# Mixture-of-experts block: three experts' token lists in the projection, seven lists per step after it, and expert weights in two halves from ScalarE's queue

**Profiler page.** How to read it: one execution, slowest core, us unless ns; L and a number is a source line. 1 busy time by engine, 2 the same in 40 slices (tenths; PEclk the granted TensorE clock), 3 DMA queues, 4 the chain that set the end, 5 groups by cost and what they waited for, 6 DMA issues and landing times. The chain is left out here.

```text
span 1833.9 us, 30100 instructions
## 1 busy us (share of the span) xinstructions
PE 1659.8 (91%) x11237; PEld 1473.5 (80%) x11238; DVE 1070.9 (58%) x2362; ACT 871.6 (48%) x1886; POOL 608.0 (33%) x826
## 2 busy tenths in 40 slices
PE   6899999999999999999999997996877797979797
PEld 3798998989999989999989996775655586857585
DVE  6577777677777677677677667476322322414231
ACT  4465565656556556556556555253322222313221
POOL 4123232233232232322323332354444534425211
PEclk9899999999999999999999998897888898989899
DMA  6010010010010100100100002773545525242422
GB/s 237 1 45 9 6 44 9 9 42 9 17 36 6 33 21 9 38 13 9 44 6 9 16 9 72 252 168 74 132 127 134 131 35 135 38 126 35 137 35 40
DMA packets 68317, 107.70 MB, mean 59 GB/s; under 512 B 20864, under 2 KB 43280, under 8 KB 68160
## 3 DMA queue, kind: packets, MB, share of 16 engines
q1 hardware_dynamic: 50368, 59.84, 11.7%
q0 software_dynamic: 17248, 45.79, 10.6%
q10 hardware_dynamic: 576, 0.40, 0.1%
HBM read 82.55 MB, written 23.45 MB: 58 GB/s over the span
## 5 line engine op out<-in xcount | busy, mean ns | idle before, releaser
L1714 PE MATMUL ps_h<-w,x_rowsT 128*128 128x512 f32 x1152 | 280.0, 401 | 1.4 <-DVE x_rowsT L1661 1.4
L1250 DVE TENSOR_TENSOR pT_l<-ps_ring,pT_h 125x448 fp32r<-125x448 f32 x384 | 237.8, 619 | 64.6 <-ACT pT_h L1137 64.0
L1084 POOL TENSOR_TENSOR prob<-ipa_exp,rsum 112x8 f32<-112x8 f32 x128 | 26.0, 203 | 725.8 <-DVE rsum L1283 725.8
L1714 PEld LDWEIGHTS ps_h<-w,x_rowsT 128*128 128x128 f32 x1152 | 215.9, 190 | 52.7 <-DVE x_rowsT L1661 1.8
L1393 PE MATMUL ps_ring<-ident,prob 112*125 112x112 f32 x1536 | 230.0, 273 | 2.2 <-DVE pT_l L1250 1.0
L1088 POOL TENSOR_SCALAR prob<-prob,rsum 112x746 f32<-112x746 f32 x256 | 228.1, 904 | 0.0
L1169 ACT ACTIVATE prob<-ps_s,nmax 112x746 f32<-112x746 f32 x256 | 226.3, 886 | 0.0
L1393 PEld LDWEIGHTS ps_ring<-ident,prob 112*125 112x125 f32 x1536 | 209.3, 190 | 6.2 <-issue 3.2
L1137 ACT CAST pT_h<-ps_ring 125x448 fp32r<-125x448 f32 x384 | 207.0, 540 | 10.4 <-PE ps_ring L1393 1.9
L1411 PE MATMUL ps_ring<-pT_h,V 125*128 125x224 f32 x768 | 182.2, 282 | 26.9 <-DVE pT_l L1250 25.8
L1371 PE MATMUL ps_ring<-ctxT_h,weights 128*128 128x376 f32 x768 | 205.2, 348 | 1.3 <-DVE ctxT_l L1232 1.3
(11 more groups left out here) (206 smaller groups left out, 3155.4 us busy)
## 6 DMA issues: line engine op xcount, KB each, us to landing
stage<-in_L_ffn_c_fc POOLq DMA_DIRECT2D x6, 3072.0 KB, 13.2
stage<-in_L_ffn_c_proj POOLq DMA_DIRECT2D x6, 1536.0 KB, 16.4
oT_scratch<-oT SPq DMA_DIRECT2D x64, 112.0 KB, 2.3
weights<-oT_scratch SPq DMA_DIRECT2D x8, 896.0 KB, 6.2
stage<-in_L_ffn_c_fc SPq DMA_DIRECT2D x2, 3072.0 KB, 16.7
ctx_flat<-in_ctx SPq DMA_DIRECT2D x16, 375.0 KB
x_flat<-in_x SPq DMA_DIRECT2D x8, 448.0 KB, 13.3
x_ring<-in_x SPq DMA_DIRECT2D x8, 448.0 KB, 9.1
```

The costliest lines, as they stand in the source:

```text
L1250: last = nc.vector.tensor_tensor(pT[1][at], ps[0:KC, 0:4 * TQ].rearrange("p (c n) -> p c n", c=4), pT[0][at].bitcast(F32), ALU.subtract)
L1714: mm = nc.tensor.matmul(ps_h[:, j], xT[:, a, c], W1[buf][:, m, c, j * 512:(j + 1) * 512], start=(n == 0), stop=(n == 3 * XC - 1))
```

**Old kernel.**

| what | value |
|---|---|
| median of 3 runs | 1838.64 us (1838.26 to 1841.4) |
| the profiled execution's own time | 1835.65 us |
| its span from first to last instruction | 1833.9 us |
| TensorE busy in the span | 1659.8 us (91%) |
| VectorE, ScalarE, GpSimd busy | 1070.9, 871.6, 608.0 us |
| indirect DMAs that write lists, L428 | x128, 1141 ns each on GpSimd |
| expert stage, 1279 to 1834 us: TensorE busy, granted clock | 457.48 of 555 us, 0.92 |
| ScalarE, VectorE, GpSimd busy in that stage | 148.88, 155.43, 208.16 us |

**Computes.**

```python
x = x + cross_attention(layernorm(x), ctx_768, ...)      # 8 x 224 tokens of 512
# then the mixture of experts, on xf = layernorm(x):
scores = softmax(xf @ w_gate)                            # 8 experts
weights, idx = top_k(scores, 2)
h = einsum('ecd,edf->ecf', exp_x, c_fc)                  # exp_x: each expert's tokens; 512 -> 1536
a, g = split(h, 2, axis=-1)
exp_out = einsum('ecf,efd->ecd', silu(a) * g, c_proj)    # 768 -> 512
out[t] = sum over the token's two experts of weight * exp_out
return x + out
```

**Modification.** Three experts' lists, not two, are written in the projection for the first 12 tiles. The other 84 lists are written seven per step, in the first two steps of experts 0 to 5, three before the add and four behind it. The loads of expert weights leave GpSimd's queue: ScalarE issues them in its own hardware queue, half of the pieces once the first three are split and the other half once all six are. ScalarE's loop over pairs of experts is written out.

```diff
+FIRST = 3
+PER_STEP = 7
...
+def expert_half(dram, stage, e, i):
+
+    fc, proj = expert_weights(dram, stage, e)
+    half = PIECES // 2
+    if i == 0:
+        return ((fc[0][:, 0:half], fc[1][:, 0:half]),)
+    return ((fc[0][:, half:], fc[1][:, half:]), proj)
...
-            sp.wait_ge(listed, 16 * (2 * NT - LATE))
+            sp.wait_ge(listed, 16 * (FIRST * (NT - LATE) + LATE))
...
-                    for e in range(1 if T >= NT - LATE else 2):
+                    for e in range(1 if T >= NT - LATE else FIRST):
...
-        w_loaded = [sem(f"{k}_loaded") for k in ("c_fc", "c_proj")]
+        w_loaded = [sem(f"half{i}_loaded") for i in range(2)]
...
-                    sp.wait_ge(listed, e * (16 * NT) + LATE * 16)
+                    sp.wait_ge(listed, e * (16 * 2 * PER_STEP) + LATE * 16)
...
+            rest = [(T, 2) for T in range(NT - LATE, NT)] + [(T, e) for e in range(FIRST, E) for T in range(NT)]
+
+            def list_more(e, k, i, j):
+
+                at = (2 * e + k) * PER_STEP
+                for T, of in rest[at + i:at + j]:
+                    list_tokens(nc, dram, const, T, of).then_inc(listed, 16)
+
             def body(g, e, k):
                 pool.wait_ge(x_turned, g + 2)
                 pool.sem_inc(passed, 1)
                 gather(g + 2)
+                if k is not None:
+                    list_more(e, k, 0, 3)
                 if not (isinstance(g, int) and g == 0):
                     add(g - 1)
-                if k is not None and e + 2 < E:
-                    for T in range(k * NT // 2, (k + 1) * NT // 2):
-                        list_tokens(nc, dram, const, T, e + 2).then_inc(listed, 16)
-                    if k == 1:
-                        pool.wait_ge(w_ready, (e + 1) * PIECES)
-                        for i in range(2):
-                            pool.dma_start(*expert_weights(dram, stage, e + 2)[i]).then_inc(w_loaded[i], 16)
+                if k is not None:
+                    list_more(e, k, 3, PER_STEP)
...
-                    elif c in (0, FC_PIECES):
-                        act.wait_ge(w_loaded[c // FC_PIECES], e * 16 - 16)
+                    elif c == 0:
+                        act.wait_ge(w_loaded[0], e * 16 - 16)
+                    elif c == PIECES // 2:
+                        act.wait_ge(w_loaded[1], e * 32 - 32)
...
                 if k is not None and not is_last(e):
-                    weights_high(e + 1, 1 - buf, range(k * PIECES // 2, (k + 1) * PIECES // 2))
-
-            each_step(act, body)
+                    half = PIECES // 2
+                    weights_high(e + 1, 1 - buf, range(k * half, (k + 1) * half))
+                    act.wait_ge(w_ready, e * PIECES + (k + 1) * half)
+                    if e + 2 < E:
+                        for dst, src in expert_half(dram, stage, e + 2, k):
+                            act.dma_start(dst, src).then_inc(w_loaded[k], 16)
+
+            body(0, None, 0, 0, 0)
+            body(0, 0, 1, 0, 1)
+            n = steps_of(act, 0)
+            with act.Fori(2, n) as j:
+                body(0, 0, j, 0, None)
+            for e in range(1, E):
+                steps(act, e, e % 2, body)
             G = all_steps(act)
             out(G - 1)
```

**Outcome.** The edit cost 0.71% of the run time.

| | median | range | against before |
|---|---|---|---|
| before | 1838.26 us | 1833.96 to 1841.4 (5 runs, the 3 of the table above among them) | |
| after the change | 1851.29 us | 1847.82 to 1852.87 (5 runs) | ratio 1.0071, 95% interval 1.0052 to 1.009 |

The change made the kernel slower, by 0.7% or about 13 us. The forecast was 1766 us. The profiled span grew from 1833.9 to 1846.0 us.

The account below looks back on a forecast made before the run. TensorE was taken to set the expert stage's pace except where it waits for late rows. Waits -75.7, slower work -12 and returning costs +15 gave -73 us: 1766 us, between 1747 and 1796 us.

Parts of the forecast that it names:

- the 75.7 us of waits that were to go: Expert stage, TensorE's waits for rows: 88.5 us less the 12.8 us entry wait, which the change leaves alone, can go.
- the 12 us of slower work: TensorE's batch after each long wait: runs slower, about 2 us each, 12 us in all, to go with the waits.
- six long waits: Where one expert's weights are loaded: TensorE waits 11 to 13 us each, the gather standing behind the load in its queue.
- So the six waits should nearly vanish: Expert stage: load out of the gather's queue, halves started long after the gather's issue; with small waits, 75.7 us can go.
- Three lists stand before the add, so results leave later: GpSimd's steps with lists: a cost without its own size, inside 1 to 2 us for each of 12 steps, 15 us.
- allowance of 15 us: Expert stage: 1 to 2 us for each of 12 steps, for DMA sharing, later results and late ScalarE activations.
- The gather and the add still share the DMA engines: Expert stage: sharing with 4.7 MB of weights per expert costs time; no own size, inside the 15 us.
- may be late with the next activation: ScalarE casts for 4.24 us, then waits for VectorE before issuing loads; no own size, inside the 15 us.
- The 12 more lists in the projection fall where GpSimd has time: Projection: the 12 added lists were given no cost in the sum.
- The rival named for the other side: Expert stage: gather starved beside each of 12 half loads, some 12 us each, 144 against 76 us, about 1900 us; slower 0.04.

**Why the prediction was wrong.**

The main cause of the measured outcome: the change took the load out of the gather's queue, and put the add, with three lists ahead of it, beside the load. SyncE loads the list of the next gather only behind its wait for that add. With the wait for the add and its list moved behind the next gather's list, and nothing else changed, the kernel took 1795.69 instead of 1851.29 us, and TensorE's waits for rows in the stage (without the one at its entry) fell from 77.5 to 5.1 us. In the terms of the forecast's sum: the 75.7 us of waits that were to go became 77.5, and the 12 us of slower work that were to go with them became 6.5 us more of it.

Point by point:

- **That TensorE waits for rows 88.5 us in all, and that six long waits stand behind the weight load in the same queue: right.** A gather issued behind a load took 16.8 us to landing there. With the new loads alone the kernel took 1800.56 us (ratio 0.9796, interval 0.9757 to 0.9834) and the 75.7 us of waits behind the entry fell to 35.9.
- **"So the six waits should nearly vanish", 75.7 us with the small ones: wrong, and this is the step that failed.** 77.5 us of waits stood there after the change. The step looked at one reason for which the gather lands late, and not at what lets the gather be issued. The loop runs gather, three lists, add, SyncE's list for the result, SyncE's list for the next gather, gather. Once one of its DMAs met a half load it took 26.2 us around, against 13.7 us for a step; with no loads at all it took 20.0 us. This wait for the add was hidden in the kernel before, where the load in the gather's queue ended later still: the same change of order there was worth only 0.3% (1833.92 us).
- **"Three lists stand before the add, so results leave later": seen, and priced far too low.** It stood in an allowance of 15 us for everything that would come back. With all seven lists of a step behind the add the changed kernel took 1813.16 us, so the place of the three alone was worth 38 us. What was missed is that the add stands in the loop that issues the gather. With no weight loads at all, and the three lists left ahead of the add, 29.2 us of waits remained (1799.99 us), where I had expected under 15: the loop is too long by itself, and the loads add 48.3 us of waits.
- **"The gather and the add still share the DMA engines": right in kind, far too small.** In the changed kernel seven of the ten adds beside the half loads of experts 1 to 5 took 10.2 to 15.0 us to landing, against 4.9 us for the median; with SyncE's order changed, the ten gathers beside them took 7.8 to 11.5 us against 3.4. Not all of the add's time is the load's: with no loads and the three lists ahead of it, it took 6.2 to 9.6 us in the same steps. Nor does the load slow only the add: in the kernel with the new loads alone and in the one with all lists behind the add, 18 of 20 such adds took 4.6 to 6.6 us, but SyncE's one-KB list for the next gather, issued within some 5 us of a half load, took 7.1 to 14.1 us instead of 1.7, and 35.9 and 44.2 us of waits stayed. Of the sharing, the Trainium skill states under "DMA: Bandwidth & Descriptors", section "Issuing engines are not separate DMA queues": DMAs started by ScalarE, SyncE or GpSimd run on the same 16 engines and interleave, whichever engine began them. This case's trace agrees: a queue of its own for the load didn't keep the adds at 4.9 us; they took up to 15.0 us.
- **That ScalarE "may be late with the next activation": right, and hidden.** It cost 1.1 us while SyncE's order set the pace and 21.4 us (`ps_a` waiting for the activation) once that order was changed. The allowance of 15 us for everything that would come back was less than this one item.
- **That the 12 us of slower work behind the long waits go with them: wrong with the waits.** The waits of over 5 us behind the entry grew from six to nine, and the `ps_y` matmuls (the result of a step) took 158.3 instead of 151.8 us in all. The mean granted clock from 1290 us on was 0.91 after and 0.93 before. Most of the 10.1 us by which the stage behind its entry grew are these 6.5 us.
- **"The 12 more lists in the projection fall where GpSimd has time": wrong by about 2 us.** The first gather is turned at 1287.64 instead of 1285.45 us. Every profiled kernel with three experts' lists in the projection stood between 1287.6 and 1289.0 us there, those with two between 1285.4 and 1286.9. These are single profiles, so the size is rough.
- **The rival named for the other side, a gather starved beside each half load, is not what made it slower.** Gathers beside a half load are slow (7.8 to 11.5 us) but harmless when issued in time: the kernel with SyncE's order changed has them and waits 5.1 us. The sign was that of the rival, the mechanism another.

What stays open: how much of the 29.2 us without loads is the three lists' time on GpSimd and how much the slower small DMAs beside the lists (the list of the gather took 4.1 us there and 1.7 us elsewhere). No run parts them. Nor is it shown why the changed kernel with all lists behind the add (1813.16 us) was still 13 us slower than the one with the new loads and the old lists (1800.56 us). The kernel with SyncE's order changed and all lists behind the add was not run.

**What to carry to other kernels.**

When a wait is to be taken away, ask for the next one: follow what lets the late instruction be issued, around the whole loop to itself, and sum it against the length of a step. An in-order issuing engine that waits for a store before it loads the next index makes the store part of the load's path, however unrelated they are; put the early load first in its program. Here that was worth 55.6 us, and 0.3% while another wait still ended later. A big load in another queue doesn't leave small DMAs alone: count how many of them stand in series in the loop, and issue them ahead of the load or long before they are needed.

**What the runs showed of the hardware.**

- Beside a half load of 2304 KB from ScalarE's queue, small indirect DMAs from GpSimd's queue took longer to landing: gathers 7.8 to 11.5 us instead of 3.4 (changed kernel with SyncE's order changed), adds with three lists ahead of them 6.7 to 15.0 us instead of 4.9 (changed kernel). Behind a whole load in its own queue a gather took 16.8 us at most (before). With three lists ahead and no load an add took 6.2 to 9.6 us.
- The half loads of the changed kernel were no quicker than whole ones: 15.2 and 16.6 us median to landing for the two main pieces (2304 and 1536 KB), against 13.2 and 16.4 us before (3072 and 1536 KB). Lists, adds and gathers ran beside them. With the new loads and the old lists it was 14.4 and 12.2 us.
- A load of one KB (the list of the next gather, from SyncE) took 7.9 us to landing beside a weight load from GpSimd's queue (issued at 1340.08 us with the new lists and the old load), and 7.1 to 11.9 us within some 5 us of a half load from ScalarE's queue (new loads, old lists, experts 1 to 5), against a median of 1.7 us before.
- SyncE's program loads two lists in a row, the first behind a wait for the add. The Trainium skill, "DMA: Bandwidth & Descriptors", section "Anatomy of one DMA — SWDGE (gpsimd) path", states that semaphore waits are done by the issuing sequencer and never by the DMA engines. The trace of the changed kernel fits it: the two lists leave one behind the other, at 1380.41 and 1381.68 us, both after the add's landing at 1379.59 us, although the second needs nothing of the add.
